# Attention positions spread over the partition quarters, with tiled products in two halves, and small work moved between engines

**Profiler page.** How to read it: one execution, slowest core, us unless ns; L and a number is a source line. 1 busy time by engine, 2 the same in 40 slices (tenths; PEclk the granted TensorE clock), 3 DMA queues, 4 the chain that set the end, 5 groups by cost and what they waited for, 6 DMA issues and landing times.

```text
span 703.0 us, 21016 instructions
## 1 busy us (share of the span) xinstructions
PE 501.0 (71%) x6274; PEld 369.6 (53%) x6274; DVE 557.4 (79%) x2076; ACT 414.1 (59%) x1065; POOL 417.6 (59%) x459
## 2 busy tenths in 40 slices
PE   1677558689999999999866560887878888778000
PEld 1555424356677777667655550655655665556000
DVE  5767701566999999999999863899999999899295
ACT  1377745446665665565632421688788888777253
POOL 7188830211467777777766774367666766567354
PEclk9999959899999999999999955899999999999655
DMA  3033212222333333333311613233333333322697
GB/s 108 23 91 106 69 45 94 90 95 102 100 110 111 109 121 104 121 104 120 108 63 58 192 59 95 76 95 97 90 94 92 91 90 91 89 85 66 179 325 231
DMA packets 90723, 73.59 MB, mean 105 GB/s; under 512 B 9631, under 2 KB 77727, under 8 KB 90527
## 3 DMA queue, kind: packets, MB, share of 16 engines
q1 hardware_dynamic: 72223, 50.03, 24.1%
q0 software_dynamic: 8832, 17.93, 7.6%
q10 hardware_dynamic: 9600, 4.72, 2.3%
HBM read 36.57 MB, written 36.07 MB: 103 GB/s over the span
## 4 chain that ended last, share of the span: by engine, by line
DVE 49%; issue 16%; PE 11%; POOL 8%; DMA 7%; ACT 3%; DVEq 2%; ACTq 2%; SPq 1%; POOLq 0%
DVE bdt L1263 7%; DVE SS L1077 4%; DVE bdt L1254 4%; DVE bdt L1267 3%; POOL bdt L530 3%; POOL bdt L538 3%; PE ps L820 2%; DMA bdt<-ys_d 2%; DVE small L1085 2%; DVE bdt L1260 2%; DVE QVP L1095 2%; DVE small L1103 2%; DVE gc L1191 2%; DVE bdt L1262 2%; DVE uc L1195 2%
## 5 line engine op out<-in xcount | busy, mean ns | idle before, releaser
L577 POOL DMA_INDIRECT ys_d<-bdt x144 | 140.4, 975 | 82.8 <-issue 58.1
L560 POOL DMA_INDIRECT xs_d<-bdt,small x128 | 137.0, 1070 | 35.9 <-issue 35.0
L703 ACT ACTIVATE bdt<-QVP 128x424 f32 x144 | 80.2, 557 | 50.5 <-issue 47.4
L548 POOL TENSOR_TENSOR SS<-SS,small 128x512 f32<-128x512 f32 x32 | 32.9, 1048 | 94.7 <-DVE small L1081 94.7
L924 PE MATMUL ps<-bdt 128*128 128x192 f32 x288 | 77.0, 350 | 0.0
L928 PE MATMUL ps<-W,bdt 128*96 128x128 f32 x144 | 45.6, 317 | 41.1 <-DVE bdt L1270 38.5
L820 PE MATMUL ps<-Kb,QVP 32*32 32x128 f32 x2048 | 71.6, 278 | 0.0
L633 ACT ACTIVATE bdt<-ps 128x512 f32<-128x512 f32 x64 | 38.1, 597 | 49.2 <-PE ps L820 49.2
L820 PEld LDWEIGHTS ps<-Kb,QVP 32*32 32x32 f32 x2048 | 53.5, 107 | 16.3 <-issue 15.9
L933 PE MATMUL ps<-bdt 128*128 128x128 f32 x288 | 57.7, 282 | 0.0
L707 ACT ACTIVATE bdt<-bdt 128x96 f32<-128x96 f32 x144 | 51.8, 360 | 7.9 <-DVE bdt L1262 7.9
(11 more groups left out here) (210 smaller groups left out, 1340.6 us busy)
## 6 DMA issues: line engine op xcount, KB each, us to landing
bdt<-xs_d SPq DMA_DIRECT2D x144, 64.5 KB
bd_d<-bdt SPq DMA_DIRECT2D x16, 528.0 KB, 3.5
BD<-bd_d SPq DMA_DIRECT2D x32, 256.0 KB
bdt<-ys_d SPq DMA_DIRECT2D x32, 256.0 KB, 4.1
res_d<-bdt SPq DMA_DIRECT2D x32, 128.0 KB, 2.2
res<-res_d SPq DMA_DIRECT2D x16, 256.0 KB, 8.0
out<-bdt ACTq DMA_DIRECT2D x16, 256.0 KB, 3.9
ys_d<-bdt POOLq DMA_INDIRECT x144, 2.3
```

Source lines behind the costliest of these rows:

```text
L560: pool.indirect_dma_start(out=xs_d, out_offset=bass.IndirectOffsetOnAxis(ap=sl32[s].bitcast(I32)[:, k * TILES + t:k * TILES + t + 1], axis=0),
L577: pool.indirect_dma_start(out=ys_d, out_offset=bass.IndirectOffsetOnAxis(ap=place[s].bitcast(I32), axis=0), in_=ye[s], in_offset=None).the ...
L703: act.activation(mine[s], table[:, bass.ds(c, TW)], ACT.Copy).then_inc(mine_ready, 1)
```

**Timings so far.**

| what | number |
| --- | --- |
| median of three runs | 706.38 us (705.66 to 707.91) |
| the profiled execution, and its span | 705.06 us, 703.0 us |
| busy: VectorE (DVE), TensorE (PE) | 557.4 us (79%), 501.0 us (71%) |
| busy: GpSimd (POOL), ScalarE (ACT) | 417.6 us (59%), 414.1 us (59%) |
| score addition of one chunk to the next (L1077, chain of waits) | from 241.38 to 258.32 us |

**Reference program.**

```python
h = _L0_tok_ref(x, kernel, bias, kernel_scale)          # conv, + bias, cos
h = h + attn(_layernorm(h));  h = h + ffn(_layernorm(h))

def attn(w):                                             # w: [32 (i), 254 (b), 128]
    wn = _layer_norm(w, gamma, beta)
    q_h, k_h, v_h = split(wn @ Wqkv.T)                   # 8 heads of 16
    AC = einsum('ibnd,jbnd->ijbn', q_h + r_w_bias, k_h)
    BD = _rel_shift(einsum('ibnd,jnd->ijbn', q_h + r_r_bias, r_k))
    prob = softmax((AC + BD) / 4, axis=1)
    return w + einsum('ijbn,jbnd->ibnd', prob, v_h).reshape(32, 254, 128) @ Wo

def ffn(x):
    z = swiglu5(x @ shared_w1 + shared_b1) @ shared_w2 + shared_b2
    w, idx = top_k(softmax(x @ gate_w + gate_b), 2)      # 2 of 16 experts
    y = sum over the two experts of w / sum(w) * (swiglu5(x @ w1[e] + b1[e]) @ w2[e] + b2[e])
    return y + z
# swiglu5 clips both halves: g = clip(h[::2], -c, c); u = clip(h[1::2], -d, d)
```

**Patch.** Positions, not head pairs, lie over the partition quarters of the scores: position 4k+r goes to quarter r. A product of head pair q and position 4k+r reads partition quarter q and writes quarter r, or the reverse for the value products, so all sixteen 32x32 tiles are used. Head pairs 0 and 1 are made first, then 2 and 3, each pair member in a bank of its own; other work of TensorE is put between the halves. V is projected with the tokens on the partitions, and ScalarE copies it, where VectorE had turned it. The clips of the shared expert take two instructions instead of four. The row number that travels with each token is copied by ScalarE from a table made once, where VectorE had computed it.

```diff
@@ -199,12 +199,13 @@
         S = [SS[:, u * GROUPS * CC:(u + 1) * GROUPS * CC] for u in range(2)]
         Kb = [sb(f"Kb{u}", CB * 128) for u in range(2)]
         BD = [sb(f"BD{u}", GROUPS * CC) for u in range(2)]
-        turn4 = sb("turn4", 128, BF16)
+        turn4 = sb("turn4", QUADS * 128, BF16)
         rel_bias = sb("rel_bias", 128, BF16)
         res = [sb(f"res{u}", CC) for u in range(2)]
 
         xf = [[bdt[:, k * POSP * SEG + u * TILES * XW:k * POSP * SEG + (u + 1) * TILES * XW].rearrange("p (t c) -> p t c", c=XW)
                for u in range(4)] for k in range(2)]
+        row_place = sb("row_place", 2 * TOKT)
         xfT = sb("xfT", CC)
         tT = sb("tT", CC)
         gc = sb("gc", TILES * IH)
@@ -652,10 +653,20 @@
                 act.activation(S[s % 2], S[s % 2], ACT.Exp, scale=SCALE).then_inc(exped, 1)
 
             def at_copy(n, s):
-                act.wait_ge(pv_ps, n + 1)
+                act.wait_ge(pv_ps, 2 * n + 2)
                 after(act, wo_ps, n)
-                act.activation(at.rearrange("p (g b i) -> p b g i", g=GROUPS, i=SEG), bank(3, 2).rearrange("p (b g i) -> p b g i", g=GROUPS, i=SEG),
-                               ACT.Identity, bias=bv).then_inc(at_ready, 1)
+                o = at.rearrange("p (g c r i) -> p r c g i", g=GROUPS, r=2, i=SEG)
+                for u in range(2):
+                    i = act.activation(o[:, u], bank(3 + u).rearrange("p (c g i) -> p c g i", g=GROUPS, i=SEG), ACT.Identity, bias=bv)
+                i.then_inc(at_ready, 1)
+
+            def v_copy(n, s):
+                act.wait_ge(v_ps, n + 1)
+                after(act, pv_ps, 2 * (n - 3))
+                act.activation(Vt[s], bank(4), ACT.Copy).then_inc(vt_ready, 1)
+
+            def row_places(n, k):
+                return cols(row_place[:, k * TOKT:(k + 1) * TOKT], n, TILES)
 
             def norm_ffn(n, s):
                 act.wait_ge(nmr_ready, n + 1)
@@ -664,6 +675,7 @@
                         act.wait_ge(q, 2 * 16 * PAIRS // 4)
                 if n >= 4:
                     act.wait_ge(sent[s], (n - s) * 32)
+                act.activation(xf[0][s][:, :, D], row_places(n, 0), ACT.Copy)
                 for t in range(TILES):
                     i = act.activation(xf[0][s][:, t, 0:D], cols(wnT, n * TILES + t, D), ACT.Identity,
                                        scale=rstd_t[s % 2][:, t:t + 1], bias=nmr_t[s % 2][:, t:t + 1])
@@ -676,6 +688,7 @@
 
             def twin(n, s):
                 act.wait_ge(xf_ready, n + 1)
+                act.activation(xf[1][s][:, :, D], row_places(n, 1), ACT.Copy)
                 act.activation(xf[1][s][:, :, 0:D], xf[0][s][:, :, 0:D], ACT.Copy).then_inc(twin_ready, 1)
 
             def swish_tanh(n, s):
@@ -694,7 +707,7 @@
 
             act.wait_ge(params_ready, 1)
             act.wait_ge(rel_steps, 5)
-            staged(act, CHUNKS, [(product_copies, 1), (q_copy, 0), (norm_ffn, 5), (tt_copy, 7), (at_copy, 4), (weight_exp, 6), (swish_tanh, 6), (twin, 5), (xft_copy, 5), (k_copy, 0), (exps, 2)], 4, CHUNKS)
+            staged(act, CHUNKS, [(product_copies, 1), (q_copy, 0), (norm_ffn, 5), (tt_copy, 7), (at_copy, 4), (weight_exp, 6), (v_copy, 3), (swish_tanh, 6), (twin, 5), (xft_copy, 5), (k_copy, 0), (exps, 2)], 4, CHUNKS)
 
             def fetch(n, s):
                 i = rowe.bitcast(I32)
@@ -806,39 +819,57 @@
                 after(pe, k_sb, n)
                 pe.matmul(bank(4), wkp, cols(wnT, n), start=True, stop=True).then_inc(k_ps, 1)
 
-            def ac(n, s):
+            def ac_half(n, s, h):
+                after(pe, ar_sb, 4 * n + 2 * h)
+                for q in (2 * h, 2 * h + 1):
+                    pe.matmul(bank(1 + q % 2), turn4[0:96, q * 128:(q + 1) * 128], rel_bias[0:96].unsqueeze(1).to_broadcast([96, 4, 128]),
+                              start=True, stop=False)
+                for k in range(4):
+                    for r in range(QUADS):
+                        b = 4 * k + r
+                        for q in (2 * h, 2 * h + 1):
+                            rq, rr = slice(q * SEG, (q + 1) * SEG), slice(r * SEG, (r + 1) * SEG)
+                            i = pe.matmul(bank(1 + q % 2)[rr, k * 128:(k + 1) * 128], Q[s % 2][rq, b * SEG:(b + 1) * SEG],
+                                          Kb[s % 2][rq, b * 128:(b + 1) * 128], start=False, stop=(k == 3), tile_position=(q * SEG, r * SEG))
+                            if k == 3 and r == QUADS - 1:
+                                i.then_inc(ac_ps, 1)
+
+            def ac_first(n, s):
                 pe.wait_ge(k_sb, n + 1)
                 pe.wait_ge(qb_ready, n + 1)
-                for u in range(4):
-                    after(pe, ar_sb, 4 * n + u - 1)
-                    o = bank(1 + u % 2)
-                    pe.matmul(o, turn4[0:96], rel_bias[0:96].unsqueeze(1).to_broadcast([96, 4, 128]), start=True, stop=False)
-                    for k in range(4):
-                        b = 4 * u + k
-                        for q in range(QUADS):
-                            rq = slice(q * SEG, (q + 1) * SEG)
-                            i = pe.matmul(o[rq, k * 128:(k + 1) * 128], Q[s % 2][rq, b * SEG:(b + 1) * SEG],
-                                          Kb[s % 2][rq, b * 128:(b + 1) * 128], start=False, stop=(k == 3), tile_position=(q * SEG, q * SEG))
-                    i.then_inc(ac_ps, 1)
+                ac_half(n, s, 0)
+
+            def ac_second(n, s):
+                ac_half(n, s, 1)
 
             def v_proj(n, s):
                 pe.wait_ge(k_sb, min(n + 3, CHUNKS))
                 after(pe, at_ready, n)
-                pe.matmul(bank(4), w("wv"), cols(wnT, n), start=True, stop=True).then_inc(v_ps, 1)
-
-            def pv(n, s):
+                for t in range(TILES):
+                    i = pe.matmul(bank(4)[:, t * 128:(t + 1) * 128], cols(wnT, n * TILES + t, 128), w("wv"), start=True, stop=True)
+                i.then_inc(v_ps, 1)
+
+            def pv_half(s, h):
+                p = PT[s % 2].rearrange("p (g c) -> p g c", g=GROUPS)
+                for k in range(4):
+                    for q in range(QUADS):
+                        for r in (2 * h, 2 * h + 1):
+                            rq, rr = slice(q * SEG, (q + 1) * SEG), slice(r * SEG, (r + 1) * SEG)
+                            c0, o0 = (4 * q + k) * SEG, (2 * k + h) * 64
+                            i = pe.matmul(bank(3 + r % 2)[rq, o0:o0 + 64], Vt[s][rr, k * 128 + q * SEG:k * 128 + (q + 1) * SEG],
+                                          p[rr, :, c0:c0 + SEG], start=True, stop=True, tile_position=(r * SEG, q * SEG))
+                return i
+
+            def pv_first(n, s):
                 pe.wait_ge(pt_ready, n + 1)
                 pe.wait_ge(vt_ready, n + 1)
                 pe.wait_ge(k_sb, min(n + 4, CHUNKS))
                 after(pe, h1_ready, n)
-                p = PT[s % 2].rearrange("p (g c) -> p g c", g=GROUPS)
-                for b in range(CB):
-                    c = slice(b * SEG, (b + 1) * SEG)
-                    for q in range(QUADS):
-                        rq = slice(q * SEG, (q + 1) * SEG)
-                        i = pe.matmul(bank(3, 2)[rq, b * 64:(b + 1) * 64], Vt[s][rq, c], p[rq, :, c],
-                                      start=True, stop=True, tile_position=(q * SEG, q * SEG))
-                i.then_inc(pv_ps, 1)
+                pv_half(s, 0).then_inc(pv_ps, 1)
+
+            def pv_second(n, s):
+                pe.wait_ge(pv_ps, 2 * n + 1)
+                pv_half(s, 1).then_inc(pv_ps, 1)
 
             def wo(n, s):
                 pe.wait_ge(at_ready, n + 1)
@@ -897,7 +928,7 @@
             pe.wait_ge(params_ready, 1)
             pe.wait_ge(b1sh_in, 16)
             pe.wait_ge(rel_steps, 5)
-            staged(pe, CHUNKS, [(ac, 1), (q_proj, 0), (turn_t, 7), (pv, 4), (z_products, 7), (ranks, 6), (v_proj, 3), (wo, 4), (xft, 5), (k_proj, 0), (first_products, 5)], 4, CHUNKS)
+            staged(pe, CHUNKS, [(ac_first, 1), (q_proj, 0), (turn_t, 7), (ac_second, 1), (pv_first, 4), (z_products, 7), (pv_second, 4), (ranks, 6), (v_proj, 3), (wo, 4), (xft, 5), (k_proj, 0), (first_products, 5)], 4, CHUNKS)
 
 
             pe.wait_ge(seen_ready, CHUNKS)
@@ -985,6 +1016,8 @@
             for g in range(GROUPS):
                 dve.tensor_scalar(wog[g], wop, gmask[:, g:g + 1], None, ALU.mult)
 
+            for k in range(2):
+                dve.tensor_scalar(row_place[:, k * TOKT:(k + 1) * TOKT], w("place", 0, TOKT), float(ETILES * 128 + k * TOKENS), None, ALU.add)
             dve.tensor_scalar(w("ws2")[0:IH], w("ws2")[0:IH], par[0:IH, E, 1:2], 0.5, ALU.mult, ALU.mult).then_inc(params_ready, 1)
             dve.wait_ge(setup_mm, 1)
             dve.tensor_tensor(bq, bank(6)[:, 72:73], rwrr[:, 0:1], ALU.add)
@@ -1006,8 +1039,8 @@
                               w("pmask").unsqueeze(1).to_broadcast([128, 3, QUADS]), wrdiff, None, ALU.mult).then_inc(rel_rows_ready, 1)
             for k in range(3):
```

(28 more changed lines are left out.)

**Effect.** New time over old: 1.068, so slower.

The changed kernel took 755.52 us (752.12 to 756.31, four runs) beside 706.4 us; the ratio is 1.068 (1.064 to 1.072). The forecast was 689 us, faster.

The account below looks back on a forecast made before the run. VectorE was taken to bound the steady attention stage, with TensorE hardly looser. Saving 1.24 us in each of 12 to 16 steps gives 15 to 20 us; 17.4 us off 706.4 gives 689 us, range 679 to 704 us.

Parts of the forecast that it names:

- VectorE set the pace at 16.94 us a step: Steady attention stage: VectorE, busy 38.6 of 40 us, sets the step of sixteen positions; TensorE, 38.8, is no looser.
- tiles in one row quarter work side by side: TensorE score products: eight tiles bring a step's 128 instructions from 4.3 us towards 2.3 us.
- tiles running one after another: Slower case: tiles in one row quarter serialize, 6.5 us more TensorE work a step, about 780 us; chance of slower 0.11.
- enough to follow VectorE: TensorE in a steady step: shorter score products save an estimated 1 to 2 us, enough to keep up with VectorE.
- ScalarE ... should carry that: ScalarE takes some 1.1 us more per step, but was busy only 25.6 of 40 us, so has room.
- VectorE's own saving: VectorE in a steady step: turn of V, place writes and clips together save 1.24 us.
- the place writes: VectorE in a step: the two small place writes go, saving 0.15 us.
- The clips: VectorE, shared expert: four clips become two of 384 columns at 0.58 us each, saving 0.47 us a step.
- The turn of V: VectorE in a step: the turn of V goes, saving 0.62 us of the chain of waits.
- Twelve to 16 steps: Of sixteen steps, 12 to 16 gain 1.24 us each, 15 to 20 us; first and last are not held by VectorE.
- the gain of 17 us: Whole kernel: 17.4 us off 706.4 us, giving 689 us.
- Nothing after about 400 us changes: Kernel after about 400 us: no change in time expected.

**Why the prediction was wrong.**

The main cause of the 49 us is TensorE's new order of work. In the changed kernel the shared expert's second product stands between the two halves of the value products. It waits 2.8 us in each step for a copy by ScalarE, which is made after the score copies, the Q copy and 1.65 us of normed tokens. The second value half comes after it, so ScalarE's copy of the attention result is late too, and the V projection waits 1.2 us more. Over nine steady steps TensorE's idle time rose from 1.4 to 4.6 us a step, its busy time only from 15.6 to 15.8 us, and the step from 17.0 to 20.4 us. Two runs show the cause from both sides. With the value halves put together again, and all else of the change kept, the kernel took 712.2 us instead of 755.5. With only the new order put into the kernel before, it took 744.2 us, where the kernel before took 704.4 on the same chip.

Point by point:

- That VectorE set the pace at 16.94 us a step, with TensorE hardly looser, was right: 38.6 and 38.8 of 40 us busy.
- That tiles in one row quarter work side by side was right: 64 score products took 1.15 us, 18 ns each, where 32 had taken 1.08 us; a step's 128 took 2.3 us, as estimated. The way to the slower side that the forecast named, tiles running one after another, did not happen. (Its price was put low as well: 6.5 us in 12 to 16 steps are 78 to 104 us, so 784 to 810 us and not 780.)
- The step that failed is "enough to follow VectorE", and with it "ScalarE ... should carry that". Both came from amounts of work, and the amounts were right or better: with the waits removed TensorE was busy 1.4 us less a step than before (1 to 2 us forecast), and ScalarE had 0.6 to 0.7 us more to do, not 1.1. But the work moved in between: the Q projection and a turn now stand ahead of the second score half, and half of the value products behind the wait. Before, 2.24 us of value products ran while ScalarE caught up, and the product behind them waited 0.2 us. Now 1.0 to 1.4 us of them run there, and the wait is 2.8 us. ScalarE was busy only 21.5 of 40 us and still held the step, as its copies came late in its list.
- The granted clock was left out. It was 1.00 in this stage before and 0.79 after the change: during the wait it went to the lower of its two levels and stayed there for some 8 us of the work that followed, and the V and output projections took 2.05 and up to 3.12 us. They took 1.13 and 1.95 us in a run with 16 added products in the wait, in steps in which the clock was about 0.96. So the clock adds some 2 us of work to a step in those two rows, as much as the score products had saved. The low clock is not what made the step long in the first place: with the order alone on the kernel before, the clock stayed at 0.93 to 0.97 in that stage, and the step still took 20.1 us.
- VectorE's own saving, forecast at 1.24 us a step, came to 0.75 us once the waits were removed (steady step 16.27 against 17.02 us, with both value halves together and ScalarE's two copies ahead of the normed tokens). From start to start of the instructions the place writes gave 0.14 us of the 0.15 forecast. The clips gave 0.37 us of 0.47: 1.17 us from the first clip to the next addition, as forecast, but they had taken 1.54, not 1.63. The turn of V gave 0.27 us of its 0.62: from the addition ahead of it to the second pass behind it there were 1.78 us with it and 1.51 us without. The first of those passes took up to 0.87 us now, where it had taken 0.52. The tanh was not what it lost by: in six of nine steps it was done well before the pass began, and in the other three the pass began later, took less and ended no more than 0.03 us later. It now ran while GpSimd's multiplication of the scores still ran, and ended some 0.4 us after that in every steady step. That the one holds up the other was not tested.
- "Twelve to 16 steps" was too many. Nine steps between the seventh and sixteenth score addition ran at the steady pace. In the first six the kernel with these waits removed took 92.0 us, 4.2 us longer than before, at a clock of 0.50 against 0.91 and 1.00. With all that mended the kernel took 703.2 us, ratio 0.998 (0.996 to 1.000), so the gain of 17 us was not there in any order tried.
- "Nothing after about 400 us changes" missed as well: from the last score addition to the end there were 353.0 us against 342.4. At 400 to 450 us TensorE waited 9.7 us, in three steps, for the copy ahead of the same second product, and with the value halves together the stretch was 342.4 us again.
- VectorE's wait for the tanh, 4.6 us a step, looks like a cause in the list of waits. In the steady steps it was none: with the copy of V moved behind the tanh it fell to 2.1 us, and the steady step stayed at 20.4 us. Only the stretch behind the last score addition got shorter by it, by 6.0 us.

What stays open: why the clock of the kernel with the waits removed is low in the first steps, and whether that is what those steps lost. Its shorter products and the changed order of the score halves both lie there, and they were not tried apart.

**What to carry to other kernels.**

When work is cut on an engine that is nearly full, look at what that work covered: list for each product the copy it waits for, and what the engine does meanwhile, in the order of both lists. Here it paid to put a product that waits for another engine behind the work that waits for nothing, and the copy that it waits for ahead of work that nobody needs yet. A split into halves is free only if no one needs the second half soon. And a saving on paper is the time from start to start in the timeline: a pass that starts earlier may run beside another engine's work and take longer.

**What the runs showed of the hardware.**

Eight 32x32 tiles, four in each of two row quarters, took f32 products of 128 columns at 18 ns an instruction against 34 ns on four diagonal tiles, both at full clock. Products of 64 columns took 17.5 ns on four diagonal tiles at full clock. On eight tiles they took 18 ns at the lower clock (64 in 1.18 us), and at full clock 13 to 22 ns, at best 64 in 0.84 us. So they too can gain from eight tiles.

A wait of 2.7 to 2.9 us of TensorE was followed by some 8 us at the lower clock, in which it was busy most of the time; the clock went down less than 1 us after the last product ahead of the wait. In one step of the kernel with the waits removed idle stretches of at most 0.9 us still preceded a slice of 0.52.

In that kernel a VectorE pass over 384 columns took 0.87 us when it began 0.45 us before the end of a GpSimd multiplication, and 0.56 us when it began 0.1 us before that end. In the kernel before it took 0.52 us, 0.55 us after that end.
